# Values of two units issued one after the other in the attention loop of a fused attention and FFN kernel

**Profile.** How to read it: one execution, slowest core, us unless ns; L and a number is a source line. 1 busy time by engine, 2 the same in 40 slices (tenths; PEclk the granted TensorE clock), 3 DMA queues, 4 the chain that set the end, 5 groups by cost and what they waited for, 6 DMA issues and landing times.

```text
span 422.1 us, 6433 instructions; the slowest of 8 cores (417.2 to 422.1 us)
## 1 busy us (share of the span) xinstructions
PE 349.1 (83%) x2172; PEld 273.4 (65%) x2172; DVE 292.2 (69%) x558; ACT 254.8 (60%) x591; POOL 153.7 (36%) x149
## 2 busy tenths in 40 slices
PE   0466759959959689599597778899999999999995
PEld 0344646847847568478465556587778887888873
DVE  2987865957939659469497398779766657556563
ACT  3224683846928738559276395756566667665653
POOL 1393511302102112012021022457666568566562
PEclk9976896998989969889899696999999999999999
DMA  8878391690963915909659100000000002000002
GB/s 204 244 79 111 51 112 40 83 118 2 120 81 49 112 34 78 98 2 110 54 173 112 11 3 2 0 2 0 2 1 1 2 0 99 2 0 3 0 0 99
DMA packets 27568, 24.20 MB, mean 57 GB/s; under 512 B 7312, under 2 KB 20624, under 8 KB 27408
## 3 DMA queue, kind: packets, MB, share of 16 engines
q1 hardware_dynamic: 27120, 23.14, 38.3%
q10 hardware_dynamic: 416, 0.66, 0.8%
HBM read 9.11 MB, written 2.10 MB: 27 GB/s over the span
## 4 chain that ended last, share of the span: by engine, by line
PE 51%; DMA 15%; DVE 14%; ACT 7%; issue 6%; SPq 5%; POOL 2%; POOLq 0%; DVEq 0%; ACTq 0%
DMA kstack<-kT 13%; PE misc_c L911 8%; PE et_ps L1554 6%; PE scores L1536 6%; PE scores L1537 5%; SPq L187 4%; ACT e L386 3%; PE misc_b L1554 3%; PE av_ps L1554 3%; PE misc_a L911 3%; PE misc_a L1536 3%; PE misc_a L1537 3%; PE scores L979 2%; DVE mx L706 2%; PE et_ps L921 2%
## 5 line engine op out<-in xcount | busy, mean ns | idle before, releaser
L386 ACT ACTIVATE e<-scores,shift 128x128 f32<-128x128 f32 x256 | 73.5, 395 | 43.9 <-DVE shift L709 42.0
L706 DVE TENSOR_REDUCE mx<-scores 128x4 f32<-128x512 f32 x64 | 43.7, 683 | 37.6 <-PE scores L979 37.4
L979 PE MATMUL scores<-kstack,qstack 96*128 96x256 f32 x128 | 32.5, 349 | 39.9 <-DMA kstack<-kT 28.8
L1346 POOL TENSOR_TENSOR part<-part 128x512 f32<-128x512 f32 x43 | 56.4, 1313 | 18.4 <-DVE part L1465 18.4
L1465 DVE SCALAR_TENSOR_TENSOR part<-scores,gu_scale_columns,part 128x512 f32<-128x512 f32 x58 | 43.4, 749 | 26.4 <-ACT part L1404 26.0
L1404 ACT ACTIVATE part<-scores,gu_scale_columns 128x512 f32<-128x512 f32 x58 | 39.7, 686 | 28.8 <-PE scores L1537 28.8
L395 ACT ACTIVATE et<-et_ps 128x512 f32<-128x512 f32 x64 | 39.9, 626 | 20.3 <-PE av_ps L1001 19.5
L979 PEld LDWEIGHTS scores<-kstack,qstack 96*128 96x128 f32 x128 | 21.1, 213 | 45.4 <-DMA kstack<-kT 30.4
L1536 PE MATMUL scores<-zT,w_gu 128*128 128x512 f32 x116 | 46.7, 403 | 2.3 <-DVE part L1465 1.9
L261 POOL TENSOR_TENSOR qr<-qr,sine_products 128x512 f32<-128x512 f32 x8 | 10.4, 1296 | 97.4 <-DVE sine_products L684 97.4
L1537 PE MATMUL scores<-zT,w_gu 128*128 128x512 f32 x116 | 45.3, 391 | 0.0
(11 more groups left out here) (140 smaller groups left out, 725.8 us busy)
## 6 DMA issues: line engine op xcount, KB each, us to landing
kstack<-kT SPq DMA_DIRECT2D x48, 128.0 KB, 7.8
qstack<-qT SPq DMA_DIRECT2D x24, 256.0 KB, 5.8
x_all<-in_x SPq DMA_DIRECT2D x8, 256.0 KB, 8.0
out<-x_all SPq DMA_DIRECT2D x8, 256.0 KB, 2.1
dn_scale<-in_L_ffn_down_scales SPq DMA_DIRECT2D x1, 1408.0 KB, 6.3
wq_raw<-in_L_xattn_Wq SPq DMA_DIRECT2D x1, 1024.0 KB, 9.8
wo_raw<-in_L_xattn_Wout SPq DMA_DIRECT2D x1, 1024.0 KB, 12.9
ctx<-in_ctx SPq DMA_DIRECT2D x7, 128.0 KB, 8.0
```

Of the source, the lines that this page charges most:

```text
L386: last = act.activation(b.e[u % 2][:, i * P:(i + 1) * P], S[u % 2][:, i * P:(i + 1) * P], ACT.Exp, scale=HD ** -0.5, bias=b.shift[u % 2][: ...
L706: dve.reduce_max(b.mx[u % 2][:, :], S[u % 2][:, :].rearrange("p (h k) -> p h k", k=P), AX.X).then_inc(sem.mx_done, 1)
L979: last = nc.tensor.matmul(S[u % 2][:, 2 * P * i:2 * P * (i + 1)], b.qstack[n % 2][:, 2 * u + i, :], b.kstack[n % 2][:, 2 * u + i, :, :], s ...
L1346: engine.tensor_tensor(x[:, :], x[:, :], b.part[kind][1][i % RING][:, :], ALU.add).then_inc(sem.up_added if kind else sem.gate_added, 1)
```

**Old kernel.**

| | before |
|---|---|
| time, median of 3 runs | 424.35 us (423.93 to 425.5) |
| profiled execution, span of its slowest core | 422.1 us (the eight cores 417.2 to 422.1) |
| TensorE matmul busy | 349.1 us, 83% |
| VectorE busy | 292.2 us, 69% |
| ScalarE busy | 254.8 us, 60% |
| GpSimd busy | 153.7 us, 36% |
| chain that ended last | PE 51%, DMA 15% (kstack<-kT 13%), DVE 14%, ACT 7% |
| mean granted TensorE clock, dies 0 and 1 | 0.927 and 0.930 |

**Task.**

```python
def xattn(x, ctx, pos, Wq, Wkv, Wout, bout):      # 32 heads of 16
    q = rope(x @ Wq, pos)
    k, v = split(ctx @ Wkv)
    k = rope(k, pos)
    w = softmax(einsum('bqhd,bkhd->bhqk', q, k) / 4)
    return einsum('bhqk,bkhd->bqhd', w, v) @ Wout + bout

def ffn(x):                                        # 4-bit weights, scales per group of 128
    h = silu(x @ gate.T) * (x @ up.T)              # inner width 1408
    y = h @ down.T
    return y / rms(y)

x = x + xattn(layernorm(x), ctx, pos, ...)
x = x + ffn(layernorm(x))
```

**Patch.** In the six passes of the loop on TensorE the calls of values for units 6, 2 and 4 are placed later, directly ahead of those for units 7, 3 and 5. For units 4 and 5 the pair also stands ahead of scores(n, 2), where values(t, 5) stood behind it. Units 0 and 1 were already together. The order on all other engines and all waits are the same.

```diff
@@ -1064,11 +1064,10 @@
                 e_transpose(t, 0)
-                if t >= 1:
-                    values(p, 6)
                 k_project(n)
                 e_transpose(t, 1)
                 if t >= 1:
+                    values(p, 6)
                     values(p, 7)
                 scores(t, 3)
@@ -1083,12 +1082,12 @@
                 scores(t, 5)
                 e_transpose(t, 3)
-                values(t, 2)
                 unit_transpose(mc_unit, MC, sem.qlo_done, n + 1)
                 if t >= 1:
                     attn_transpose(p)
                 e_transpose(t, 4)
                 scores(t, 6)
+                values(t, 2)
                 values(t, 3)
                 v_project(n)
@@ -1103,13 +1102,13 @@
                 scores(n, 0)
                 scores(n, 1)
                 q_project(n + 1)
-                values(t, 4)
 
                 pe.wait_ge(sem.gu_copied, ma_unit + 1)
                 ctx_transpose(n + 1)
                 e_transpose(t, 7)
+                values(t, 4)
+                values(t, 5)
                 scores(n, 2)
-                values(t, 5)
```

**Outcome.** Run time went up by 0.62%.

| | before | changed |
|---|---|---|
| time, median | 423.77 us (16 runs) | 426.8 us (16 runs) |
| ratio, 95% interval | 1 | 1.0062 (1.0042 to 1.0082) |
| profiled execution, span of its slowest core | 422.1 us | 425.6 us (time of that execution 427.42 us) |
| TensorE, VectorE, ScalarE busy | 349.1, 292.2, 254.8 us | 347.6, 289.5, 254.0 us |

The waits of the changed kernel on its slowest core, core 3 (engine, line, releaser, us in total, times, longest us). They answer, which are of core 5: the wait for the k stack has grown from 28.8 to 30.2 us, and ScalarE's wait for products of values from 19.5 us in 7 waits to 27.4 us in 12.

The account below looks back on a forecast made before the run. The prediction took the chain through the k transfer, from one k stack's landing to the next, as the bound. Six passes at 0.09 us added 0.5 us to 424.35 us, giving 424.9 us; it forecast 424.8 us, range 423.2 to 427.0 us.

Parts of the forecast that it names:

- the class that was given a chance of 0.17: Whole kernel: slower than before by over 0.5%, chance 0.17.
- the sum: Whole kernel: six passes, each 0.09 us later, add 0.5 us to 424.35 us, giving 424.9 us.
- The k chain: Loop passes: waits from one k stack's landing to the next set the end; 0.63 - 0.54 = 0.09 us later per pass.
- The pairs' saving: TensorE: a pair of values takes 0.65 us, a single 0.43 us; at most 0.21 us saved per pair, not reaching the end.
- The strongest way to the other side: If TensorE, not VectorE, releases rope_k in most passes, removing values(6) there saves up to 0.43 us in each of six: 421.8 us.
- The opposite risk: ScalarE: copies of units 0 and 7, behind a later values(6), delay q_hi and the q transfer 0.5 us a pass: 427.4 us.
- the first one: Loop passes: TensorE waits 28.8 us in all for kstack<-kT; only work shifting that transfer's start can move the end.

**Why the prediction's range held and its sum did not.**

The forecast was 424.8 us, no more than 0.5% from before, with a range of 423.2 to 427.0 us. The change measured 0.62% slower, 426.8 us against 423.77 us: inside the range, near its upper end, and in the class that was given a chance of 0.17. The range held because it was wide on the slower side; the sum gave 0.5 us of loss and 2.6 us were measured.

In what follows the q transfer is the spreading of the rotated q (qstack<-qT, three copies of 256 KB) and the k transfer that of k (kstack<-kT, six of 128 KB), both issued by the sync engine, q first; q_hi is the copy on ScalarE that releases the q transfer. A pass is the time from one batch's k stack to the next one's. Times after q_project are means of 40 passes, those between the landings of the k stack in one profiled execution.

**Main cause of the outcome.** Moving values(4) and values(6) later holds back copies on ScalarE which stand ahead of q_hi. The q transfer is issued 0.55 us later in each pass (6.82 to 7.37 us after q_project), and the pass ends 15.9 us after it on average, before and after the change. Five passes with both moves make 5 x 0.55 = 2.75 us, and 2.6 us were measured. Moving q_hi one place up on ScalarE, with TensorE's order left as changed, brought the issue back to 6.90 us, the pass from 28.88 to 28.14 us (28.12 us before) and the loss from 2.6 to 1.0 us by the ratios, 1.0023 (1.0 to 1.0047) to the kernel before.

**The limit: right place, wrong transfer.** The prediction said that TensorE stands still for the k stack and that only work that moves the start of "that transfer", the k one, can move the end. The wait is for the k stack, but the k transfer's own start does not set when it lands. Doing the k copy twice issued it 0.63 us later and left the pass at 27.93 us; doing the q copy twice issued q 0.62 us later and lengthened the pass by 0.73 us. Over eight kernels the mean time from the q issue to the next pass was 15.79 to 15.90 us (single passes 14.9 to 16.9 us), while that from the k issue varied from 11.69 to 12.85 us. The k copies queue behind the q copies. The DMA row of the kernel before on core 5, in the window from 120 to 150 us, allows it to be seen. It gives busy tenths in 40 slices of 0.75 us; the leading 99 is the end of the transfers of the pass before. q was issued at 132.79 us, and from 134.25 us to 149.25 us, past the start of the next pass at 149.05 us, the DMA engines are busy in every slice.

```profile
DMA  9900000000000000003999999999999999999990
```

By the Trainium skill, "DMA: Bandwidth & Descriptors", section "Queues, rings and completion order", the transfers that the sync engine issues use one ring on each DMA engine, and descriptors are consumed in ring order. The traces agree: 15.79 to 15.90 us whatever the k issue did.

**The k chain: the small sum was right, its two terms not, and it was the wrong chain to sum.** The sum was 0.63 us of delay from values(4) less 0.54 us of idle time on VectorE ahead of rope_k, its rotation of k: 0.09 us a pass. The k transfer's issue moved by 0.12 us (10.29 to 10.41 us after q_project), and k_project started 2.70 us after q_project in both kernels, as told. But values(4) and the copies behind it came 0.77 us later, not 0.63 us, and the idle time ahead of rope_k was 0.61 us on average before and 0.05 us after; rope_k itself started 0.05 us later. That 0.09 and 0.12 us lie so close is in part luck.

**The pairs' saving: right that it would not show.** TensorE's matmul time fell from 349.1 to 347.6 us, on different cores, and the kernel got slower. With values(6) alone moved, the k transfer was even issued 0.45 us earlier, and the kernel took 424.49 us, no faster.

**The strongest way to the other side: its price does not exist.** It gave 421.8 us if TensorE released rope_k and values(6), no longer ahead of k_project, were worth up to 0.43 us a pass. The condition held: TensorE released rope_k in all 40 passes of the kernel before. The gain did not follow. With values(6) alone moved VectorE started rope_k 3.83 us after q_project instead of 4.39 us, more than the 0.43 us named, and the pass stayed at 28.09 us.

**The opposite risk: this is what happened, and it was left out of the sum.** The prediction named the copies of units 0 and 7 behind a later values(6), a q transfer 0.5 us later a pass and 427.4 us. Measured were 0.55 us and 426.8 us. Its mechanism was told incompletely. Of the two copies only unit 0's waits for values(6); that of unit 7 waits for values(5). And with values(6) moved alone q was issued at 6.80 us, no later at all. It takes values(4) as well, which alone costs 0.26 us. The copy of unit 0 had room: it started 3.83 us after q_project before, the copy behind it (of the value sums, which waits for values(7)) 5.21 us after, and a copy holds ScalarE for 0.49 us, so it could slip by 0.89 us. With values(6) alone moved it slipped by 0.88 us. With both it slipped by 1.44 us, and the 0.55 us beyond the room are the delay of q.

So the step that failed is the first one, that only the start of the k transfer can move the end: it put the delay of the q transfer at nothing in the sum. The runs showed 0.55 us a pass there.

**The stretch up to q_project's end: longer in the profile, not shown to be part of the loss.** From a pass's start to q_project's end it took 5.44 us on average before and 5.63 us changed, 0.19 us with a standard error of about 0.12 us. Its length goes with TensorE's granted clock. The windows of three consecutive passes on core 5, before and changed (us, busy of each engine, granted clock, DMA share, GB/s):

```profile
121.00:126.00 5.00, 5.00 (x20) 3.87 (x22) 2.68 (x7) 1.14 (x4) 0.00 (x0) 0.66 0.13 29
149.05:155.30 6.25, 6.25 (x16) 4.65 (x16) 2.68 (x7) 1.14 (x4) 0.00 (x0) 0.50 0.03 7
178.70:185.00 6.30, 6.30 (x31) 4.94 (x32) 3.29 (x9) 1.70 (x6) 0.00 (x0) 0.69 0.01 3
```

```profile
122.40:127.60 5.20, 5.20 (x14) 4.26 (x15) 2.66 (x7) 1.14 (x4) 0.00 (x0) 0.50 0.12 28
151.90:158.20 6.30, 6.30 (x38) 5.16 (x38) 3.65 (x9) 1.15 (x4) 0.00 (x0) 0.68 0.04 10
180.60:186.00 5.40, 5.40 (x15) 4.43 (x16) 2.28 (x7) 1.14 (x4) 0.00 (x0) 0.50 0.01 3
```

Where the mean granted clock was 0.50 of the 2.4 GHz level, that is 1.2 GHz, q_project took 5.27 to 5.32 us; where it was 0.66 to 0.69, a mean over both levels, it took 4.20 to 4.31 us (two of these windows, 178.70 and 151.90, reach about 1.1 us past its end). TensorE stood still for 4.39, 4.86 and 5.10 us ahead of the three passes before and for 4.95, 5.17 and 5.28 us ahead of the changed ones, so the length of the standstill alone does not tell which clock comes.

The stretch took over 5.8 us in 12 of 40 passes before and in 20 of 40 changed. The three kernels that issue q late have 17 to 20 such passes, the five others 9 to 12, and doubling the q copy, which leaves TensorE's program alone, gives 20. That is a hint that a late q transfer and slow passes go together, and no more: each count is of one execution, and with values(4) and values(6) moved and values(2) not, where q is as late as in the changed kernel, the mean was 5.45 us, as before. The 2.75 us of the later q issue account for the measured loss without it.

**What to carry to other kernels.**

When an engine waits for the last of several transfers on one queue, look for the first transfer of the burst: if the DMA engines are busy without a gap from there to the landing, as here, its issue sets the end, and the chain into the transfer that is waited for has slack. Two moves that each cost little can cost more together, when each one alone still leaves an in-order engine a gap and both together fill it. Putting small matmuls together saved nothing here, where TensorE waits in every pass anyway, and it delayed what ScalarE copies ahead of the critical transfer. Placing that copy one place earlier took back 0.47 of the 0.55 us a pass; whether it would gain in the kernel before was not tried.

**What the runs showed of the hardware that was not expected.**

The burst of nine q and k transfers took 15.79 to 15.90 us on average from first issue to the next pass in eight kernels, whether its k part was issued 3.03 or 4.10 us after its q part. In the pass read of the kernel before, from 136.3 to 149 us, the DMA engines moved 125 GB/s meanwhile. A single unit of values holds TensorE's issue for 126.32 - 125.97 = 0.35 us in the kernel before, and a pair for 133.61 - 133.04 = 0.57 us there, so pairing saves 0.13 us at most, less than the 0.21 us that the busy times suggest.
